# A layer of cosine products as one pipeline of 32 units instead of five stages

**Profile.** One profiled execution on the slowest core, in us unless ns is written; L12 is line 12 of the kernel. 1 busy time (PEld: TensorE's weight loads), 2 busy tenths in 40 slices (PEclk: granted clock), 3 DMA queues, 4 the chain that ended last, 5 costly groups with the idle time before them and its releaser, 6 DMA issues. The chain is left out here.

```text
span 8532.0 us, 101768 instructions
## 1 busy us (share of the span) xinstructions
PE 6731.9 (79%) x37262; PEld 2340.4 (27%) x37262; DVE 6260.8 (73%) x12006; ACT 5496.7 (64%) x4244; POOL 1769.6 (21%) x1553
## 2 busy tenths in 40 slices
PE   8999999996887329993967777678877778677886
PEld 3333333322443203331422111222222222222222
DVE  6777777776765563336887777889978988789885
ACT  3222322213555252223579999999999999899995
POOL 5655666550001220002610000000000000000002
PEclk9999999997888559996989999899999999999998
DMA  1000000000010000000000000000000000000000
GB/s 48 1 1 1 1 1 1 1 1 24 23 26 13 7 0 0 0 0 3 1 6 1 1 1 1 1 1 1 1 11 1 1 1 1 11 1 1 1 1 23
DMA packets 24154, 45.64 MB, mean 5 GB/s; under 512 B 10394, under 2 KB 13724, under 8 KB 22558
## 3 DMA queue, kind: packets, MB, share of 16 engines
q1 hardware_dynamic: 23710, 39.67, 1.5%
HBM read 14.49 MB, written 8.39 MB: 3 GB/s over the span
## 5 line engine op out<-in xcount | busy, mean ns | idle before, releaser
L2438 ACT ACTIVATE aa_tanh<-aa_tanh 128x4096 f32<-128x4096 f32 (+8 forms) x1280 | 3687.6, 2966 | 119.3 <-DVE aa_tanh L2615 119.1
L2615 DVE TENSOR_SCALAR aa_tanh<-aa_f_times,aa_g_bias 128x1024 f32<-128x1024 f32 (+18 forms) x5120 | 2979.8, 644 | 594.0 <-PE aa_scores L2483 589.7
L2483 PE MATMUL aa_scores<-aa_tanh,aa_w_spread 128*32 128x512 f32 (+8 forms) x18432 | 2181.6, 588 | 823.5 <-ACT aa_tanh L2438 728.8
L2483 PEld LDWEIGHTS aa_scores<-aa_tanh,aa_w_spread 128*32 128x32 f32 x18432 | 584.6, 113 | 2254.5 <-ACT aa_tanh L2438 1048.4
L278 POOL TENSOR_TENSOR near_tap_weights<-near_hat_y_mask,near_hat_x 128x1024 f32<-128x1024 f32 x400 | 938.0, 2366 | 475.0 <-PE near_weights_spread L570 466.3
L584 PE MATMUL near_out_sum<-near_weighted,near_w_out 128*128 128x512 f32 x1984 | 1001.1, 628 | 24.0 <-DVE near_weighted L357 13.5
L570 PE MATMUL near_weights_spread<-near_tap_weights,near_spread_consts 36*64 36x512 f32 x6272 | 801.0, 611 | 19.2 <-DVE near_weighted L357 13.1
L2497 PE MATMUL aa_out_sum<-aa_weights,aa_normed 128*128 128x512 f32 (+3 forms) x1152 | 649.5, 648 | 120.6 <-DVE aa_weights L2624 120.6
L346 DVE TENSOR_TENSOR near_weighted<-near_weights_spread,near_values 128x1024 f32<-128x1024 f32 x496 | 589.6, 1220 | 154.3 <-PE near_weights_spread L570 154.2
L346 DVE TENSOR_TENSOR near_weights_spread<-near_weights_spread,near_values 128x1024 f32<-128x1024 f32 x288 | 354.0, 1229 | 342.4 <-PE near_weights_spread L570 342.4
L2405 POOL TENSOR_SCALAR aa_group_normed<-x_rows,norm_scale,aa_shift_plus 128x128 f32<-128x128 f32 x96 | 75.8, 802 | 2452.6 <-PE aa_turned L2524 1780.0
(11 more groups left out here) (372 smaller groups left out, 7141.9 us busy)
## 6 DMA issues: line engine op xcount, KB each, us to landing
l_taps<-l_scan_in_out SPq DMA_DIRECT2D x256, 64.0 KB, 2.0
x_rows<-in_x SPq DMA_DIRECT2D x4, 2048.0 KB, 14.0
out_x<-x_rows SPq DMA_DIRECT2D x4, 2048.0 KB, 6.3
qa_x<-in_L_attn_w SPq DMA_DIRECT2D x1, 1024.0 KB, 5.8
L_ffn_expert_w<-in_L_ffn_expert_w SPq DMA_DIRECT2D x2, 512.0 KB
near_spread_consts<-in_deform_consts SPq DMA_DIRECT2D x1, 805.5 KB, 8.2
l_weights<-in_mamba SPq DMA_DIRECT2D x1, 557.0 KB
consts_sb<-in_consts SPq DMA_DIRECT2D x1, 516.5 KB
```

Of the source, the lines that this page charges most:

```text
L2438: a.activation(TH[:, (4 * n + tt) % PLACES, 0:length], TH[:, (4 * n + tt) % PLACES, 0:length], ACT.Tanh).then_inc(th_ready, 1)
L2483: last = t.matmul(sp_[32 * q:32 * q + 32, n % 2, s:e], W2S[:, tt, :], TH[:, (4 * n + tt) % PLACES, o + s:o + e], start=tt == 0, stop=tt == ...
L2615: ins = v.tensor_scalar(TH[:, (4 * n + tt) % PLACES, at[q]:at[q] + w - s], FR[:, m % 2, lo + s:CHUNK], GB[:, key:key + 1], None, ALU.add)
```

**Old kernel.**

| what | value |
|---|---|
| time, median of 3 runs | 8531.46 us (8526.73 to 8537.41) |
| the profiled execution's own time | 8533.87 us |
| its span in the trace | 8532.0 us |
| TensorE busy | 6731.9 us (79%) |
| VectorE busy | 6260.8 us (73%) |
| ScalarE busy | 5496.7 us (64%) |
| GpSimd busy | 1769.6 us (21%) |

**Task.**

```python
t = t + _L2_attn_ref(_ln_t(t), theta_attn, phi_ffn, w1, b1, w2, b2, gamma1, beta1, gamma2, beta2)

def _quantum_attn(x, theta):
    a = x.reshape(B, S, 16, 8) + theta
    cp = jnp.cumprod(jnp.cos(a), axis=-1)
    out = jnp.concatenate([cp[..., -1:], cp[..., 1:]], axis=-1)
...
attn = _quantum_attn(x, theta_attn)
x1 = _layernorm(x + attn, gamma1, beta1)
q = jnp.cos(phi) * jnp.cos(x1[..., :8])
h = relu(einsum('bsq,fq->bsf', q, w1) + b1)         # w1: 2048 x 8
ffn = einsum('bsf,ef->bse', h, w2) + b2             # w2: 128 x 2048
return _layernorm(x1 + ffn, gamma2, beta2)
```

**Change tried.**

`to_tokens` goes, and `quantum_layer` becomes one block without hardware loops, in which unit n passes through all steps: in turn t TensorE turns the tokens of unit t + 10, GpSimd normalizes unit t + 6, the cosines are those of unit t + 5, the products and first sum those of t + 4, the second norm those of t + 2, the feed-forward part is that of unit t, and its output is normalized and added for t - 3 and t - 4. The statistics of a norm are worked up for two units (eight tiles) at a time. All normalizing moves from ScalarE to GpSimd (`norm`), with the multiplications by gamma1 and gamma2 and the addition of beta2; the adding of beta1 stays with VectorE, and the sums as well. ScalarE takes the ReLU of 10 of a unit's 16 banks and VectorE of 6. The turned tokens and the turned output of the feed-forward part share one bank of PSUM (`fp`). The weights come turned from the host in one array, by two loads. `N.moments`, `N.factors` and `N.scalar` are those of the kernel before, with a range of tiles. The diff is cut: all of the old body is left out, and of the new one the engines' orders are kept.

```diff
-def to_tokens(nc, T, C, N):
...
 def quantum_layer(nc, d, T, C, N):
...
+    nf, NU, NQ, SET = 2048 // P, TT // 4, 4, 4
...
+        U, A, KR, CS = sb("normed", [P, 3, BANK]), sb("angle", [P, 2, BANK]), sb("turns", [P, BANK]), sb("cosine", [P, 2, BANK])
+        U2, U3 = sb("first_norm", [P, BANK]), sb("second_norm", [P, BANK])
+        CQ, KQ = sb("q_angle", [P, 2, 32]), sb("q_turns", [P, 32])
+        SQ = sb("q_cosine", [P, 32])
+        QS, QT = sb("q_block", [P, 2, 4, 4, 32]), sb("q_T", [P, 2, BANK])
+        HR = sb("hidden_rows", [P, 2, 4, BANK])
+        FS = sb("ffn_out", [P, 2, BANK])
...
+        block = ctx.enter_context(nc.Block())
+        TURNS = range(-10, NU + 4)
...
+        def by_scalar(q):
+            return (0, 2) if q % 2 == 0 else (0, 1, 2)
...
+        @block.gpsimd
+        def _(pool):
+            def norm(n, dst, src, ready):
+                for k in range(4):
+                    t = 4 * n + k
+                    last = pool.tensor_scalar(dst[:, k * P:(k + 1) * P], src[:, t * P:(t + 1) * P], N.scale[:, t:t + 1], N.shift[:, t:t + 1], ALU.mult, ALU.add)
+                last.then_inc(ready, 1)
+            def products(n):
+                pool.wait_ge(cs_ready, 1 + n + 1)
+                c = eights(CS[:, n % 2, :])
+                for k in range(1, 8):
+                    ins = pool.tensor_tensor(c[:, :, k], c[:, :, k], c[:, :, k - 1], ALU.mult)
+                    if k < 7:
+                        ins.then_inc(cp_step, 1)
+                        pool.wait_ge(cp_step, 1 + 6 * n + k)
+                    else:
+                        ins.then_inc(prod_ready, 1)
+            pool.memset(QS[:, :, :, :, :], 0.0).then_inc(prep, 1)
+            pool.wait_ge(prep, 1 + 1)
+            pool.memset(QS[:, :, :, :, 8:9], 1.0).then_inc(prep, 1)
+            for t in TURNS:
+                if exists(t + 4):
+                    products(t + 4)
+                if exists(t + 2):
+                    n = t + 2
+                    pool.wait_ge(sc1, 1 + n // 2 + 1)
+                    if n:
+                        pool.wait_ge(x1_ready, 1 + n)
+                    norm(n, U2, V, b_step)
+                    pool.wait_ge(b_step, 1 + n + 1)
+                    pool.tensor_tensor(tiles4(U2[:, :]), tiles4(U2[:, :]), per_tile(G1), ALU.mult).then_inc(u2_ready, 1)
+                if exists(t + 6):
+                    n = t + 6
+                    pool.wait_ge(sc0, 1 + n // 2 + 1)
+                    if n >= 3:
+                        pool.wait_ge(w_ready, 1 + n - 2)
+                    norm(n, U[:, n % 3, :], T, u_ready)
+                if exists(t - 3):
+                    n = t - 3
+                    pool.wait_ge(sc2, 1 + n // 2 + 1)
+                    if n:
+                        pool.wait_ge(t_sum, 1 + n)
+                    norm(n, U3, V, d_step)
+                    pool.wait_ge(d_step, 1 + 2 * n + 1)
+                    pool.tensor_tensor(tiles4(U3[:, :]), tiles4(U3[:, :]), per_tile(G2), ALU.mult).then_inc(d_step, 1)
+                    pool.wait_ge(d_step, 1 + 2 * n + 2)
+                    pool.tensor_tensor(tiles4(U3[:, :]), tiles4(U3[:, :]), per_tile(B2R), ALU.add).then_inc(u3_ready, 1)
+        @block.scalar
+        def _(a):
...
+            for t in TURNS:
+                if t == -6:
+                    a.wait_ge(phi_ready, 1 + 3)
+                    a.activation(CP8[:, :], PH8, ACT.Sin, scale=TWOPI).then_inc(cp_ready, 1)
+                for q in range(NQ):
+                    if q == 0 and exists(t + 9):
+                        a.wait_ge(token_turned, 1 + t + 10)
+                        a.activation(T[:, cols(t + 9)], fp[:, :], ACT.Copy).then_inc(token_ready, 1)
+                    if exists(t):
+                        for g in by_scalar(q):
+                            a.wait_ge(h_ready, 1 + (t * NQ + q) * SET + g + 1)
+                            a.activation(HR[:, q % 2, g, :], hp[:, g, :], ACT.Relu).then_inc(ha, 1)
                     if q == 0:
+                        if exists(t + 1):
+                            q_cosines(t + 1)
+                        if exists(t - 1):
+                            store_out(t - 1)
+                    elif q == 1:
+                        if exists(t + 5):
+                            cosines(t + 5)
+                    elif q == 2:
+                        if exists(t + 1):
+                            store_q(t + 1)
+                        if t % 2 == 0 and exists(t - 1):
+                            N.scalar(a, var2, std2, t // 2, 4 * (t - 2), 4 * t)
+                    elif t % 2 == 0 and exists(t + 8):
+                        N.scalar(a, var0, std0, t // 2 + 5, 4 * (t + 8), 4 * (t + 10))
+                    elif t % 2 and exists(t + 4):
+                        N.scalar(a, var1, std1, (t + 5) // 2, 4 * (t + 3), 4 * (t + 5))
+            N.scalar(a, var3, std3)
...
+        @block.tensor
+        def _(t_):
...
+            def turn_tokens(n):
+                if n:
+                    t_.wait_ge(token_ready, 1 + n)
+                if exists(n - 11):
+                    t_.wait_ge(vsum, 1 + n - 10)
+                for k in range(4):
+                    last = t_.transpose(fp[:, k * P:(k + 1) * P], T[:, (4 * n + k) * P:(4 * n + k + 1) * P], C["ident"])
+                last.then_inc(token_turned, 1)
...
+            for t in range(-10, NU + 1):
+                for q in range(NQ):
+                    if exists(t):
+                        hidden(t, q)
+                    if q and exists(t):
+                        second(t, q - 1)
+                    elif q == 0 and exists(t - 1):
+                        second(t - 1, NQ - 1)
+                    if q == 1 and exists(t - 1):
+                        turn_out(t - 1)
+                    if q == 2 and exists(t + 1):
+                        turn_q(t + 1)
+                    if q == 3 and exists(t + 10):
+                        turn_tokens(t + 10)
+        @block.vector
+        def _(v):
...
+            for t in TURNS:
+                for q in range(NQ):
+                    if exists(t):
+                        for g in range(SET):
+                            if g not in by_scalar(q):
+                                v.wait_ge(h_ready, 1 + (t * NQ + q) * SET + g + 1)
+                                v.tensor_scalar(HR[:, q % 2, g, :], hp[:, g, :], 0.0, None, ALU.max).then_inc(hv, 1)
+                    if q == 0:
+                        if t % 2 and exists(t + 7):
+                            N.factors(v, norm_ch, std0, (t + 7) // 2 + 1, 4 * (t + 7), 4 * (t + 9))
+                            v.sem_inc(sc0, 1)
+                        if t % 2 == 0 and exists(t + 2):
+                            N.factors(v, norm_ch, std1, t // 2 + 2, 4 * (t + 2), 4 * (t + 4))
+                            v.sem_inc(sc1, 1)
+                        if t % 2 and exists(t - 2):
+                            N.factors(v, norm_ch, std2, (t - 1) // 2, 4 * (t - 3), 4 * (t - 1))
+                            v.sem_inc(sc2, 1)
+                        if exists(t + 5):
+                            angles(t + 5)
+                        if exists(t - 4):
+                            add_tokens(t - 4)
+                    elif q == 1:
+                        if exists(t + 1):
+                            q_block(t + 1)
+                        if exists(t - 1):
+                            add_out(t - 1)
+                        if exists(t - 4):
+                            v.wait_ge(t_sum, 1 + t - 3)
+                            stats(t - 4, T, t_stats)
+                    elif q == 2:
+                        if exists(t + 4):
+                            first_sum(t + 4)
+                        if t % 2 == 0 and exists(t - 1):
+                            v.wait_ge(v2_ready, 1 + t)
+                            N.moments(v, norm_ch, var2, 4 * (t - 2), 4 * t)
+                    else:
+                        if exists(t + 9):
+                            v.wait_ge(token_ready, 1 + t + 10)
+                            stats(t + 9, T, token_stats)
+                        if t % 2 == 0 and exists(t + 8):
+                            v.wait_ge(token_stats, 1 + t + 10)
+                            N.moments(v, norm_ch, var0, 4 * (t + 8), 4 * (t + 10))
+                        if t % 2 and exists(t + 4):
+                            v.wait_ge(v_ready, 1 + t + 5)
+                            N.moments(v, norm_ch, var1, 4 * (t + 3), 4 * (t + 5))
+                        if exists(t + 2):
+                            x1(t + 2)
+            v.wait_ge(t_stats, 1 + NU)
+            N.moments(v, norm_ch, var3)
+            N.factors(v, norm_ch, std3)
...
-        to_tokens(nc, X, C, N)
         quantum_layer(nc, d, X, C, N)
```

More of the change, by code:

```diff
@@ L1517 @@
 TT = NB * NT
-GT = 8
-GW = GT * P
-NG = TT // GT
 INV2PI, TWOPI = float(1.0 / (2.0 * np.pi)), 6.283185
@@ new lines, with quantum_rows @@
+QW = 16 * P + 4 * P + 8 + 8 + 4 * P + 1
+def quantum_rows(w):
```

(170 more changed lines are left out.)

239 lines of the change are left out of this document (18 added, 221 removed).

**After the run.** The kernel now needs 4.7% less time.

| what | before | after |
|---|---|---|
| time, median | 8534.43 us (8526.73 to 8539.3, 4 runs) | 8129.81 us (8126.46 to 8143.28, 4 runs) |
| span of the profiled execution | 8532.0 us | 8141.5 us |
| TensorE, VectorE, ScalarE, GpSimd busy | 6731.9, 6260.8, 5496.7, 1769.6 us | 6697.4, 6260.1, 5493.5, 2072.6 us |

The ratio is 0.953, with a 95% interval of 0.9513 to 0.9546: the kernel is faster by 404.6 us of the medians. The profiled execution after is the longest of its four, and the layer ahead of the change ends 9.0 us later in it than in the trace before (2853.2 against 2844.2 us). From that end to the first instruction of the layer behind, the changed layer takes 719.7 us (2853.2 to 3572.9) in place of 1121.3 us (2844.2 to 3965.5), 401.6 us less. So the whole difference lies in the layer itself.

What follows compares the result with a forecast made beforehand. TensorE was to pace the pipeline: 32 units of 21 us (672), 70 us of filling and 28 of draining make 770 us in place of 1119.5, so 8531.46 - 350 = 8182 us, between 8130 and 8265 with 8 chances in 10.

Steps and rivals of the forecast that it cites:

- TensorE should pace: In the 32 overlapped units, TensorE was to be the slowest engine, at about 21 us a unit.
- The loads of the others: Work per unit beside TensorE: VectorE 14.8 us, GpSimd an estimated 12 us, ScalarE 11.1 us before its losses and gains.
- The ReLUs that went to ScalarE: In the feed-forward part, two of eight ReLUs leave VectorE: 44 us off its 517.16, leaving 14.8 us a unit.
- The unit, 21 us forecast: TensorE's 658.22 busy us over 32 units, 20.6 us, plus four token transposes: about 21 us, 672 us in all.
- The forecast's sum for the layer: Changed layer: 672 us of units, 70 us of filling and 28 us of draining, 770 us in place of 1119.5.
- filling: Start of the pipeline: ten turns at between 2.25 and 8.6 us, rising as stages join, 70 us.
- draining: End of the pipeline: about four turns of the out stage's 4.3 us and the last norm, 28 us.
- 17.3 us of waiting: Feed-forward stage: time TensorE lost at the eight loop turns, expected to go.
- The way to the other side: Units: fixed orders make TensorE wait for VectorE's side work every quarter, 35.4 us a unit, 8643 us in all; slower 0.02.

**Why the prediction was right, and where its sizes were off.**

**What the gain is.** The prediction took 8182 us, between 8130 and 8265, with 97 chances in 100 of faster. Measured were 8129.81 us, the right way by 404.6 us where 350 were forecast, and 0.2 us below the low end of the range. The main cause is the one that it named: only the feed-forward stage of the layer needed TensorE, 682 of 1119.5 us, and the other stages now run beside it. The time of the layer ahead of TensorE's first feed-forward product of nine rows shrank from 302.8 to 48.0 us, and that behind the last one from 145.1 to 33.0 us, 367 of the 402 us that the layer lost. Taken back one at a time, the turning of the tokens added 55.4 us (8185.25 us) and the third norm 108.9 us (8238.68 us). The middle, the cosines with the first two norms and the weights, was not put back; its share is read from the traces alone. Not all of it is overlap: in the 27 us of the weights' stage TensorE turned the weights, which the new kernel gets turned from the host, by two loads in place of ten, and no run sets that apart.

**Which engine paces.** "TensorE should pace" held: in the 640 us from 2908 to 3548 it was busy for 639.58. With the third norm taken out of the pipeline, GpSimd had 148 us and VectorE 62 us less to do, and the products of nine rows took 638.8 us against 638.7. The loads of the others had been sized a little low. Over the whole layer with its ends (us, then busy us and count of instructions of TensorE, its weight loads, VectorE, ScalarE and GpSimd):

```profile
2853.20:3572.90 719.70, 655.37 (x2432) 275.83 (x2432) 504.89 (x1583) 353.67 (x601) 412.97 (x707) 0.94 0.01 3
```

VectorE has 504.89 / 32 = 15.8 us a unit where 14.8 were forecast, and GpSimd 412.97 / 32 = 12.9 where 12 were, both well under TensorE's 20.2. The ReLUs that went to ScalarE, a term of that sum, bought no time here: with the ReLUs split 8 and 8 between the two engines, in place of 10 and 6, the kernel took 8128.76 us.

**The unit, 21 us forecast and 20.2 measured.** The forecast's sum for the layer was 770 us and it took 719.7: 26 us too much for the 32 units, 22 for filling and 3 for draining. For the units the forecast divided TensorE's 658.22 busy us by 32 and took the 20.6 us for the engine's own pace. But those busy us held the stretches at half clock behind each loop turn, where the engine counts as busy and gets less done: eight products of 128 rows took 6.14 us behind a turn and 3.60 us ahead of it. With the kernel before written as one body of 32 units, and nothing else changed, the products of nine rows took 626.5 us in place of 673.4, which is 46.9 us less and 19.7 us a unit, and the kernel 8488.4 us against 8527.48. The token transposes add about 0.5 us to that, which is the 20.2. The forecast had struck off 17.3 us of waiting at those turns and left the clock in. Of the eight waits that make up the 17.3 us, seven stand at turns; the eighth, 1.5 us, is at the first unit, where the new kernel waits 3.6 us. With the jump of the loop taken out alone, 6.7 of the 46.9 us went, 2.8 of them waiting and the rest mostly two shorter dips of the clock. All went when TensorE also no longer summed a turn's last quarter, and turned its output, before it began the next turn.

The Trainium skill, in "TensorE: Matmul & The Clock Gate", under "What's actually happening", says that the clock is held down by default and that activity lets it up. The traces agree: 0.50 while TensorE does the odd transpose in filling (11.96 busy of 48 us), 0.99 over the units. The same page, under "HAM oscillation — how this bites in real kernels", tells of a loop that waits at every turn and starts each turn at the low clock. The kernel before bears that out: at each of its seven turns between loop bodies TensorE idled for 3.0 to 3.1 us in two waits, and each time the clock then fell to 0.50, which cost 3.4 us. In the new kernel with a wait of 1.5 us put in at seven places the clock fell at three of them only.

**The ends, 70 and 28 us forecast, 48.0 and 25.3 measured.** Filling was priced by the old stages' time for a unit, 2.25 to 8.6 us a turn, and this term was 22 us too large. Those stages had passed blocks of eight tiles through three engines with waits; in the ten turns of filling VectorE was busy for 33.08 of 48 us and GpSimd for 29.92, each on another unit. The draining was sized well.

**The way to the other side.** A unit in which TensorE waits for VectorE's side work, at 35.4 us, did not come: TensorE's only listed wait in the units is 3.6 us at the first. A quarter's ReLUs are ready while TensorE sums the quarter before, and this stood in the old kernel's order already.

**What to carry to other kernels.**

Stages that run one after the other because a norm is computed for all tiles at once can become one pipeline when the norm's row is a single tile's: here the time was then that of the busiest engine plus the two ends, and a sum of each engine's busy time per unit found that engine. Before such a sum, look at the granted clock in the rows: busy time of TensorE at half clock holds less work, and here the pipeline that removed the waits removed it too. TensorE, which finished all work of a short loop body before it began the next, lost more there than its waiting, 6.7 us a turn against some 3; one body in place of eight, one changed number, was worth 39 us of the program's time.

**What the runs showed of the hardware.**

A short wait of TensorE did not always cost clock: of seven waits of 1.5 us, at the same place of the same order, three were followed by a dip of the granted clock and four were not. Two waits in a row, of 0.8 and up to 2.3 us, were followed by one at all seven loop turns of the kernel before. Writing a hardware loop out on three engines took 0.4 us of TensorE's waiting off each turn (2.7 us in place of 3.1).

GpSimd and VectorE were at times slower side by side on SBUF. In the timeline of the new kernel's filling (start us, us, what), VectorE's rounding and subtraction of 512 columns took 0.43 and 0.69 us while GpSimd was idle, and 0.57 and 0.82 us beside GpSimd's normalizing, whose 128 x 128 step took 0.97 us there (2.90 for three) and 0.44 us at its shortest (1.75 for four). Beside GpSimd's running products, at 2874 us, the same two of VectorE's took 0.43 and 0.69 us again. No run set this apart. In the units it cost nothing, as both had room beside TensorE; in filling its cost is not known.

```profile
2871.53 0.43 DVE L1836 TENSOR_SCALAR qa_turns<-qa_angle 128x512 f32<-128x512 f32 x1
2871.99 0.69 DVE L1837 TENSOR_TENSOR qa_angle<-qa_angle,qa_turns 128x512 f32<-128x512 f32 x1
...
2882.08 2.90 POOL L1657 TENSOR_SCALAR qa_normed<-x_rows,norm_scale,norm_shift 128x128 f32<-128x128 f32 x3
2882.68 0.57 DVE L1836 TENSOR_SCALAR qa_turns<-qa_angle 128x512 f32<-128x512 f32 x1
2883.28 0.82 DVE L1837 TENSOR_TENSOR qa_angle<-qa_angle,qa_turns 128x512 f32<-128x512 f32 x1
```
